# Attention by lags in a fused layer: the transform of w on sums and differences of lags half a period apart

**Trace summary.** How to read it: one execution, slowest core, us unless ns; L and a number is a source line. 1 busy time by engine, 2 the same in 40 slices (tenths; PEclk the granted TensorE clock), 3 DMA queues, 4 the chain that set the end, 5 groups by cost and what they waited for, 6 DMA issues and landing times.

```text
span 1288.2 us, 24300 instructions
## 1 busy us (share of the span) xinstructions
PE 1222.2 (95%) x6464; PEld 1031.1 (80%) x6464; DVE 993.5 (77%) x3396; ACT 987.9 (77%) x1858; POOL 807.1 (63%) x774
## 2 busy tenths in 40 slices
PE   3449999999999999999999999999999999999997
PEld 2337788888888888888888888888888888888886
DVE  6788877888787788878778887877888787787732
ACT  6878788877878887787888788878878887887720
POOL 2656576676667667666766766676676667666620
PEclk9969999999999999999999999999999999999999
DMA  6321221201111111111111111111111111111010
GB/s 210 104 91 58 66 67 42 66 30 59 65 65 65 41 65 33 56 65 65 65 41 65 37 53 65 65 65 41 65 39 51 65 65 65 41 65 48 11 33 33
DMA packets 29438, 77.04 MB, mean 60 GB/s; under 512 B 4320, under 2 KB 4448, under 8 KB 29408
## 3 DMA queue, kind: packets, MB, share of 16 engines
q1 hardware_dynamic: 29408, 76.69, 17.7%
HBM read 59.90 MB, written 16.78 MB: 60 GB/s over the span
## 4 chain that ended last, share of the span: by engine, by line
PE 89%; DVE 4%; ACT 3%; DMA 1%; issue 1%; SPq 0%; POOL 0%; DVEq 0%; ACTq 0%; POOLq 0%
PE bank L352 27%; PE bank L354 26%; PE bank L353 26%; PE bank L362 4%; PE bank L411 4%; PE bank L430 2%; DVE bt_lo L771 1%; DVE aw_lo L771 1%; DMA res<-a_t 1%; DVE rest L711 0%; DMA res<-x 0%; ACT wo_s L496 0%; ACT qs L496 0%; ACT bank L594 0%; ACT bt_hi L496 0%
## 5 line engine op out<-in xcount | busy, mean ns | idle before, releaser
L352 PE MATMUL bank<-aw_hi,t_hi 128*128 128x288 f32 (+1 forms) x768 | 252.5, 329 | 1.1 <-DVE t_lo L802 1.1
L354 PE MATMUL bank<-aw_hi,t_lo 128*128 128x288 f32 (+1 forms) x768 | 252.7, 329 | 0.0
L353 PE MATMUL bank<-aw_lo,t_hi 128*128 128x288 f32 (+1 forms) x768 | 252.4, 329 | 0.0
L661 POOL TENSOR_TENSOR qs<-qs,ke_i 128x512 f32<-128x512 f32 x64 | 82.6, 1291 | 258.8 <-ACT ke_i L561 258.8
L352 PE MATMUL bank<-bt_hi,t_hi 128*128 128x512 f32 x512 | 202.6, 396 | 1.4 <-DVE t_lo L802 1.1
L353 PE MATMUL bank<-bt_lo,t_hi 128*128 128x512 f32 x512 | 202.5, 395 | 0.0
L354 PE MATMUL bank<-bt_hi,t_lo 128*128 128x512 f32 x512 | 202.4, 395 | 0.0
L352 PEld LDWEIGHTS bank<-aw_hi,t_hi 128*128 128x128 f32 x768 | 144.7, 188 | 14.1 <-issue 1.3
L353 PEld LDWEIGHTS bank<-aw_lo,t_hi 128*128 128x128 f32 x768 | 144.8, 188 | 12.9
L354 PEld LDWEIGHTS bank<-aw_hi,t_lo 128*128 128x128 f32 x768 | 144.8, 188 | 11.5
L496 ACT ACTIVATE ke_r<-bank 64x512 f32<-64x512 f32 x128 | 75.6, 590 | 57.5 <-PE bank L354 56.6
(11 more groups left out here) (113 smaller groups left out, 3481.7 us busy)
## 6 DMA issues: line engine op xcount, KB each, us to landing
xa<-x SPq DMA_DIRECT2D x32, 512.0 KB, 3.3
c<-ctx SPq DMA_DIRECT2D x64, 256.0 KB, 3.5
res<-x SPq DMA_DIRECT2D x32, 512.0 KB, 3.8
out<-y SPq DMA_DIRECT2D x32, 512.0 KB, 2.9
y<-b_t SPq DMA_DIRECT2D x10, 256.0 KB, 3.1
res<-a_t SPq DMA_DIRECT2D x6, 256.0 KB, 4.1
y<-a_t SPq DMA_DIRECT2D x5, 256.0 KB, 3.1
act_in<-a_t SPq DMA_DIRECT2D x5, 256.0 KB, 4.2
```

The source lines that it names most:

```text
L352: nc.tensor.matmul(dst, st[0], mv_[0], start=start, stop=False)
L353: nc.tensor.matmul(dst, st[0], mv_[1], start=False, stop=False)
L354: return nc.tensor.matmul(dst, st[1], mv_[0], start=False, stop=stop)
L661: tt(qs[:, :], qs[:, :], ke_i[:, s, :], ALU.mult).then_inc(q_terms, 1)
```

**Old kernel.**

| quantity | value |
|---|---|
| time, median of 3 | 1289.72 us (1288.62 to 1290.75) |
| profiled execution | 1290.0 us, span 1288.2 us |
| TensorE matmul busy | 1222.2 us, 95% of the span |
| VectorE busy | 993.5 us, 77% |
| ScalarE busy | 987.9 us, 77% |
| GpSimd busy | 807.1 us, 63% |
| mean granted TensorE clock | 0.988 of full speed |

**Task.**

```python
# for each of 32 rows: x [128, 1024], ctx [128, 1024]; 8 heads of 128 channels
q, k = layernorm(x), ctx
corr = ifft(fft(q) * conj(fft(k))).real          # along the 128 positions, per channel
w, idx = top_k(corr, 9); w = softmax(w)          # the 9 best lags of each channel
x = x + sum(w[i] * v[min(idx[i] + pos, 127)] for i in range(9))    # v = ctx
# then, for each position
h = layernorm(x) @ A.T                           # 64 experts of rank 16
g = softmax over the 16 best of layernorm(x) @ Wr.T, else 0
x = x + 2 * (h * g) @ B
```

**Modification.** The lags t and t + 64 are added and subtracted before the transpose: at an even frequency the doubled period sees only the sum, at an odd one only the difference, up to a turn. VectorE makes sums and differences from w into a new tile `sa`, and normalises that. After the transpose, sums lie on partitions 0 to 63 and differences on 64 to 127. One constant matrix, whose upper and lower 64 rows serve as two stationary operands of 64 partitions by 128 columns, gives one spectrum part (both parities) in bank 5 and the other in bank 3. ScalarE copies whole tiles in place of swapped halves, the spectrum of ctx is laid out with even frequencies above odd ones, and the odd spectrum of ctx is written into the lower halves of its tiles. The matmul that makes that odd spectrum shares bank 3 with the new one and waits until it has been read.

```diff
+    h = t[:HALF] + 0.5
+    fold = np.zeros((L, L))
+    fold[:HALF, 1:HALF] = np.cos(np.outer(h, turn_e))
+    fold[:HALF, HALF:] = -np.sin(np.outer(h, turn_o))
+    fold[HALF:, 0] = alt[:HALF]
+    fold[HALF:, 1:HALF] = -np.sin(np.outer(h, turn_e))
+    fold[HALF:, HALF:] = np.cos(np.outer(h, turn_o))
...
@@ tensor
+            def folded():
+                st = const("fold_fwd")
+                up, down = slice(0, HALF), slice(HALF, L)
+                for n, (a, b) in enumerate(((0, 0), (0, 1), (1, 0))):
+                    first, final = n == 0, n == 2
+                    on_a = nc.tensor.matmul(P_WA[:, :], st[a][up, :], wt_op[b][up, :], start=first, stop=final)
+                    on_b = nc.tensor.matmul(P_WB[:, :], st[a][down, :], wt_op[b][down, :], start=first, stop=final)
+                on_a.then_inc(wa_mm, 1)
+                on_b.then_inc(wb_mm, 1)
...
+                after(pe, z1_real, u)
+                after(pe, wb_out, u)
                 three(P_KO[:, :], const("odd_fwd_v"), pair(c_op), True, True).then_inc(ko_mm, 1)
...
-                        three(P_WE[:, :], const("even_fwd"), pair(wt_op), True, True).then_inc(we_mm, 1)
                         if ffn:
-                            pe.wait_ge(t_hi, 4 * j + 2 * s + 2)
-                            pe.wait_ge(t_lo, 4 * j + 2 * s + 2)
+                            pe.wait_ge(t_hi, 4 * j + 2 * s + 1)
+                            pe.wait_ge(t_lo, 4 * j + 2 * s + 1)
...
-                        three(P_WO[:, :], const("odd_fwd"), pair(wt_op), True, True).then_inc(wo_mm, 1)
+                        folded()
@@ scalar
-                        swapped(we_s, P_WE).then_inc(we_swapped, 1)
+                        copy(wa[:, :], P_WA[:, :]).then_inc(wa_out, 1)
...
-                        swapped(wo_s, P_WO).then_inc(wo_swapped, 1)
+                        nc.scalar.activation(wb[:, :], P_WB[:, :], ACT.Identity, bias=wb_bias, scale=wb_scale)\
+                            .then_inc(wb_out, 1)
...
-                        copy(ko_r[0:HALF, :], P_KO[0:HALF, :])
-                        copy(ko_r[HALF:L, :], P_KO[0:HALF, :])
-                        copy(ko_i[0:HALF, :], P_KO[HALF:L, :])
-                        nc.scalar.mul(ko_i[HALF:L, :], P_KO[HALF:L, :], -1.0).then_inc(ko_out, 1)
+                        copy(ke_r[HALF:L, s, :], P_KO[HALF:L, :])
+                        copy(ke_i[HALF:L, s, :], P_KO[0:HALF, :]).then_inc(ko_out, 1)
@@ vector
+                tt(sa[:, :, 0:HALF], w[:, :, 0:HALF], w[:, :, HALF:L], ALU.add)
+                tt(sa[:, :, HALF:L], w[:, :, 0:HALF], w[:, :, HALF:L], ALU.subtract)
                 nc.vector.reciprocal(w_inv[:, :], w_sum[:, :]).then_inc(top_step, 1)
                 dve.wait_ge(top_step, 5 * u + 5)
-                tt(w[:, :, :], w[:, :, :], w_inv[:, :, None].broadcast_to([L, NT, L]), ALU.mult).then_inc(w_ready, 1)
+                tt(sa[:, :, :], sa[:, :, :], w_inv[:, :, None].broadcast_to([L, NT, L]), ALU.mult).then_inc(w_ready, 1)
```

More of the change, by code:

```diff
@@ L52 @@
 PLAIN = ("ident", "corr_inv")
-SPLIT = ("even_fwd", "even_fwd_v", "odd_fwd", "odd_fwd_v", "even_inv", "odd_inv")
+SPLIT = ("even_fwd", "even_fwd_v", "odd_fwd_v", "fold_fwd", "inv_1", "inv_2")
 def constant_matrices():
@@ L59, in constant_matrices, with spectrum, columns @@
     k = np.arange(1, HALF)
[L60 to L68, removed]
+    alt = 1.0 - 2.0 * (t % 2)
+    turn_e = 2 * np.pi * k / L
+    turn_o = np.pi * (2 * np.arange(HALF) + 1) / L
+    def spectrum(first, at, turn):
+        return np.concatenate([first, np.cos(np.outer(at, turn))], 1), -np.sin(np.outer(at, turn))
+    def columns(re_0, im_0, at):
+        re, im = spectrum(re_0[:, None], at, turn_e)
+        return np.concatenate([re, im_0[:, None], im], 1)
+    even_q = columns(np.zeros(L), alt, t)
+    even_v = columns(np.ones(L), alt, t)
+    even_v[L - 1, 0] += L
+    odd = np.concatenate([np.cos(np.outer(t, turn_o)), -np.sin(np.outer(t, turn_o))], 1)
     odd_v = odd.copy()
     odd_v[L - 1] -= odd.sum(0)
[L71 to L79, removed]
+    lag = np.concatenate([t[:HALF], t[:HALF - 1:-1]])
+    corr = columns(alt / 2, np.zeros(L), t).T * (2.0 / L)
+    h = t[:HALF] + 0.5
[5 more added lines that the diff above has]
+    fold[HALF:, HALF:] = np.cos(np.outer(h, turn_o))
+    at = t - 0.5
+    inv_1 = np.concatenate([alt[None] / 2, np.cos(np.outer(turn_e, at)), np.cos(np.outer(turn_o, at))]) / L
+    inv_2 = np.concatenate([np.full((1, L), 0.5), -np.sin(np.outer(turn_e, at)), np.sin(np.outer(turn_o, at))]) / L
+    return dict(ident=np.eye(L), corr_inv=corr[:, lag], even_fwd=even_q, even_fwd_v=even_v, odd_fwd_v=odd_v,
+                fold_fwd=fold, inv_1=inv_1, inv_2=inv_2)
 def high_part(a):
@@ L94, in constant_arrays @@
         parts += [hi, high_part(m[n] - hi)]
-    sign = np.where(np.arange(L) <= HALF, 1.0, -1.0).astype(np.float32)[:, None]
+    first = np.arange(L) == 0
+    sign = np.stack([np.where(np.arange(L) <= HALF, 1.0, -1.0), np.where(first, 0.0, -1.0), np.where(first, 1.0, 0.0)],
+                    1).astype(np.float32)
     return plain, np.concatenate(parts, 1).astype(np.float32), sign
@@ L117, in build @@
         split = sb("split", [L, 2 * len(SPLIT), L], fp32r)
-        sign = sb("sign", [L, 1])
+        signs = sb("signs", [L, 3])
+        sign, wb_scale, wb_bias = (signs[:, n:n + 1] for n in range(3))
         ident = plain[:, 0, :]
@@ L134, in build @@
         ke_i = sb("ke_i", [L, 2, CH])
-        ko_r = sb("ko_r", [L, CH])
-        ko_i = sb("ko_i", [L, CH])
         rest = sb("rest", [L, NT, L])
         w = sb("w", [L, NT, L])
+        sa = sb("sa", [L, NT, L])
         wt_op = [sb(f"wt_{p}", [L, CH], fp32r) for p in ("hi", "lo")]
[L140 to L145, removed]
+        z1_op = [sb(f"z1_{p}", [L, CH], fp32r) for p in ("hi", "lo")]
+        z2_op = [sb(f"z2_{p}", [L, CH], fp32r) for p in ("hi", "lo")]
+        z1 = sb("z1", [L, CH])
+        wa = sb("wa", [L, CH])
+        z2 = sb("z2", [L, CH])
+        wb = sb("wb", [L, CH])
         res = sb("res", [L, 2, D])
@@ L176, in build @@
         P_T = bank[3:5]
-        P_KO, P_WO = bank[3], bank[4]
-        P_WT = P_WE = bank[5]
+        P_KO = P_WB = bank[3]
+        P_WT = P_WA = bank[5]
         P_Q = bank[6]
@@ L188, in build @@
         split_flat = split[:, :, :].rearrange("p n l -> p (n l)")
-        const_stage = [we[:, :], wo[:, :], we_s[:, :]]
+        const_stage = [z1[:, :], z2[:, :], wa[:, :]]
         assert len(const_stage) * CH == 2 * len(SPLIT) * L
@@ L233, in build @@
         zeroed = sem("zeroed")
-        q_lo, c_lo, q_terms, e_terms, o_terms = (sem(n) for n in ("q_lo", "c_lo", "q_terms", "e_terms", "o_terms"))
-        ze, zo, ze_lo, zo_lo = (sem(n) for n in ("ze", "zo", "ze_lo", "zo_lo"))
+        q_lo, c_lo, q_terms, z1_terms, z2_terms = (sem(n) for n in ("q_lo", "c_lo", "q_terms", "z1_terms", "z2_terms"))
+        z1_sum, z2_sum, z1_lo, z2_lo = (sem(n) for n in ("z1_sum", "z2_sum", "z1_low", "z2_low"))
         ln1, ln2, rstd1, rstd2 = (sem(n) for n in ("ln1", "ln2", "rstd1", "rstd2"))
@@ L240, in build @@
             sem(n) for n in ("q_out", "q_hi", "c_hi", "wt_hi", "q_swapped", "ke_r_out", "ke_i_out", "ko_out"))
-        t_hi, we_swapped, wo_swapped, ze_hi, zo_hi, w_exp, ln_out, gate_exp = (
-            sem(n) for n in ("t_hi", "we_swapped", "wo_swapped", "ze_hi", "zo_hi", "w_exp", "ln_out", "gate_exp"))
+        t_hi, wa_out, wb_out, z1_hi, z2_hi, w_exp, ln_out, gate_exp = (
+            sem(n) for n in ("t_hi", "wa_out", "wb_out", "z1_high", "z2_high", "w_exp", "ln_out", "gate_exp"))
         split_ready = sem("split_ready")
@@ L247, in build @@
             sem(n) for n in ("mv1", "mv2", "wt_lo", "t_lo", "zc", "marked8", "w_ready", "x2"))
-        q_real, e_real, o_real = sem("q_real"), sem("e_real"), sem("o_real")
+        q_real, z1_real, z2_real = sem("q_real"), sem("z1_real"), sem("z2_real")
         gates_marked, gated, result = (sem(n) for n in ("gates_marked", "gated", "result"))
@@ L252, in build @@
         ln1_step, ln2_step, top_step, gate_step = (sem(n) for n in ("ln1_step", "ln2_step", "top_step", "gate_step"))
-        wt_mm, q_mm, ke_mm, t_mm, we_mm, wo_mm, corr_mm, ko_mm, out_mm, h_mm, y_mm = (
-            sem(n) for n in ("wt_mm", "q_mm", "ke_mm", "t_mm", "we_mm", "wo_mm", "corr_mm", "ko_mm", "out_mm",
+        wt_mm, q_mm, ke_mm, t_mm, wa_mm, wb_mm, corr_mm, ko_mm, out_mm, h_mm, y_mm = (
+            sem(n) for n in ("wt_mm", "q_mm", "ke_mm", "t_mm", "wa_mm", "wb_mm", "corr_mm", "ko_mm", "out_mm",
                              "h_mm", "y_mm"))
@@ L313, in _ @@
             sp.dma_start(plain[:, :, :], plain_c.rearrange("p (n l) -> p n l", l=L)).then_inc(const_in, 16)
-            sp.dma_start(sign[:, :], sign_c).then_inc(const_in, 16)
+            sp.dma_start(signs[:, :], sign_c).then_inc(const_in, 16)
             load_c(0, 1)
@@ L426, in body @@
                         pe.wait_ge(w_ready, v + 1)
-                        after(pe, e_real, v)
```

(103 more changed lines are left out.)

**Estimate beforehand.** TensorE, busy throughout the steady stretch, was taken as the bound; shorter passes over w, less split-array entry and exit, save 0.5 to 0.7 us a unit, 32 to 45 us over 64 units: 1257 us, range 1244 to 1288 us.

**Outcome.** The edit hardly moved the run time (+0.29%).

The changed kernel takes 1292.51 us against 1288.78 us before (medians of 17 runs each): a ratio of 1.0029, 95% interval 1.0022 to 1.0037, so 0.3% slower. The profiled execution has a span of 1291.0 us.

A forecast was written before the change was run, and what follows sets the result against it.

The forecast's parts named there:

- the slack: VectorE before the transposes of w: two half-size additions should fit into 1.4 us, if they aren't stretched too.
- The pairs: Six TensorE passes over transposed w, 1.45 us, become three side-by-side slots of 0.70 to 0.80 us; saving 0.5 to 0.7 us a unit.
- the allowance of up to 0.15 us for the split array: TensorE around the passes over w: estimated cost of entering and leaving the split array, up to 0.15 us a unit.
- ScalarE's relief: ScalarE copies fewer half tiles; claimed to be off the path, with no saving counted.
- The forecast way to the other side: Passes over w: halves don't overlap, 0.2 us a unit of switching and waiting, 1302 us; chance of slower 0.12.

**Why the prediction was wrong.**

The main cause: the sums and differences are two more VectorE operations on the way to w, and with them TensorE, which had waited for the normalised w once in the whole run (0.9 us), waits for it 31 times. They cost 29.8 us: with the two operations left out and nothing else of the work changed, the kernel takes 1262.7 us in place of 1292.5 us, 2.0% less than the kernel before. The matmul part of the change is a gain, and its price was paid elsewhere.

**The step that failed** is the slack. The prediction, 1257 us, saw 1.4 us between the normalised w and the transposes and held that two half-size additions should fit in, if they weren't stretched too; the sum had no term for the case that they are. They were. In the half of a row in which GpSimd's low parts of the products fall beside them, additions and normalisation take 0.66, 1.51 and 1.57 us, against 0.42, 0.42 and 0.69 us in the other half, and the way from the correlation's maxima to the normalised sums grew from 7.43 to 9.29 us, by 1.86 us. Not all of the 1.37 us of slack was free either: where TensorE waits, its transposes begin 0.25 us after the normalisation has ended, which leaves 1.12 us. The 1.86 us less 1.12 us are 0.74 us, and the transposes begin 0.72 us late: 0.95 us after the pass before them, in place of 0.23 us. The warning was in the profile before: the normalisation stood there with 1.84 us beside GpSimd and 0.69 us without. The prediction read both rows and still set the additions against the slack at their short size.

Of the 0.88 us a row that the kernel without sums gains on the changed one, 0.62 us is this lateness of the transposes, and 0.18 us a longer wait before the first pass over w (means of the steady rows).

**GpSimd is the larger part of it.** With the sums kept and the two operations of GpSimd left out that ran beside them, the kernel takes 1273.2 us: 19.3 of the 29.8 us come back, the second addition takes 0.41 us and the normalisation 0.69 us. That run also takes work from GpSimd's chain, so the split between stretching and mere length is approximate. In the half row without GpSimd beside them, mere length added 0.66 us to the way to w, and the transposes were not late there. The two additions alone, put into the old kernel with no matmul changed, make it 20.1 us slower (1308.9 us). The Trainium skill, page "SBUF — State Buffer", section "Who interferes with whom", says that a VectorE instruction with two SBUF inputs contends with a GpSimd instruction that reads SBUF, and that the order of issue decides which of them blocks. The traces agree: the addition that starts at 621.99 us, inside GpSimd's operation from 621.75 to 623.22 us, ends at 623.50 us.

**Why the saving could not pay for the wait.** The passes over w come early in a half row; then the correlation of the next unit, its best lags, w, and the transposes. The way from the correlation to w runs on VectorE beside a fixed stretch of TensorE's work in which no pass of w lies: 9.98 us in the half row with the stretched operations, in the kernel before and without sums alike, and 10.70 us in the changed kernel, which waits in it. A pass saved earlier starts both at once and gives this stretch no slack. So the half row is the shortened part plus the way to w, and that had become the longer one.

**The pairs: right in kind, too large in size.** The six passes over w became three pairs, each pass over half of the array's partitions. The halves run side by side as forecast. Forecast were 0.5 to 0.7 us a unit; measured, 0.45 us (a unit is half a row): with six passes over all 128 partitions in the same places the kernel without sums takes 1291.7 us in place of 1262.7 us. Three pairs take 0.89 us to the next matrix, not 0.70 to 0.80 us, and the second pass behind them comes 0.10 us late, so that the allowance of up to 0.15 us for the split array fell short. The Trainium skill, page "TensorEngine Tiling (Array Packing)", section "Key Properties", says that a change of tiling mode drains TensorE; the traces show a price on the way out, 0.33 us in place of 0.23 us for each of two steps. On the way in none can be read, as the first pass over w waits for something else there, with pairs and with full passes alike.

**A term that was missing** is that wait. One of the two results shares a bank with the transposes of the next layer's input, so the first pair waits until VectorE has read them. The old kernel had such a wait too, but with three passes over w ahead of it; in the new order it stands before the first. Even with the sums left out, the first pass over w starts 0.32 us after its predecessor or more, against 0.23 us before, and 0.15 to 0.17 us after VectorE's read has ended. The price shows in the kernel without sums and with full passes: 37.79 us a row against 37.52 us before, with the same number of full passes. The sums make the wait longer: TensorE was idle in it 16 times, 5.0 us in all, against once, 1.4 us, without them.

**What ScalarE's relief was worth** was taken for nothing. In the steady rows no gain of it was isolated. The first rows, in which TensorE waits for other engines, ended 4.1 us earlier in the changed kernel (the transposes of unit 6 start at 153.46 against 157.52 us) and 4.5 us earlier with full passes and no sums. That this is ScalarE's doing is not shown: 1.3 us of the 4.1 us stand before the first matmul, at 9.04 against 10.35 us. So the changed kernel loses 0.21 us in each of 28 rows, 5.8 us, wins 4.1 us at the start, and loses about 1 us behind the last units: 2.8 us between the two spans.

The forecast way to the other side, 1302 us by halves that do not overlap and 0.2 us a unit of switching and waiting, had the waiting right in kind and the overlap wrong.

**What to carry to other kernels.**

When work is moved from a saturated engine to one with idle time, find the wait that the moved work stands before, and price it at the durations of that very stretch: an operation shown once at 0.69 us and once at 1.84 us has a neighbour, and new operations of its kind will meet that neighbour too. Take from the slack, too, the time from the end of an operation to the start that it releases (0.25 us here). Ask also on which side of the wait the saving lies; time saved ahead of the start of a chain adds no slack to that chain. To see what a change would be worth without its side cost, leave the side cost out for one run, as was done here with the sums.

**What was not expected of the hardware.**

The stretching goes both ways, and in these traces it went with who started first. In the kernel before, normalisation and GpSimd's operation both began at 623.03 us, and the normalisation took 1.84 us. In the kernel without sums the normalisation began at 606.50 us and took 0.70 us (0.70 to 0.72 us over 26 rows), and GpSimd's operation, begun after it at 606.62 us, took 1.74 us in place of 1.29 us.

```profile
606.62 1.74 POOL L715 TENSOR_TENSOR z_lo<-z,z_hi 128x512 fp32r<-128x512 f32 x1
608.32 1.29 POOL L717 TENSOR_TENSOR z_lo<-z,z_hi 128x512 fp32r<-128x512 f32 x1
```

Leaving a split array shows over two full passes, not one: the first begins 0.33 us behind the last pair, and the second 0.33 us behind the first, where 0.23 us is usual. Where the passes that follow have 288 columns, the two steps are 0.32 and 0.24 us, where 0.23 and 0.13 us are usual.
